# A further 128x512 mask product ahead of each bank of first scores in the attention's first two steps

### Which function is being tuned?

```python
scores = jnp.einsum('bqhd,bkhd->bhqk', q, k) / jnp.sqrt(jnp.float32(D))
causal = jnp.tril(jnp.ones((T, T), dtype=bool))
scores = jnp.where(causal, scores, jnp.float32(-1e+30))
p = jax.nn.softmax(scores, axis=-1)
y = jnp.einsum('bhqk,bkhd->bqhd', p, v).reshape(B, T, C)
```

### What was edited?

For each of the 12 banks of steps 0 and 1, a product of the identity with the full 512 columns of the mask is written to the bank ahead of its mask product, which starts the bank anew.

```diff
+            def keep_busy(n):
+
+                pe.matmul(ps[:, n % 2, :], ident_b[:], masks_b[:].rearrange("p k c -> p (k c)"), start=True, stop=True,
+                          skip_group_check=True)
+
             def both_scores(one, two, n):
 
                 g, r = n // 2, 1 - n % 2
                 if one:
                     pe.wait_ge(s_max.sem, s_max.done(one[0], n - 1))
+                    if two is None:
+                        keep_busy(n)
                     score_mask(n)
```

### What did one profiled run look like?

How to read it: one execution, slowest core, us unless ns; L and a number is a source line. 1 busy time by engine, 2 the same in 40 slices (tenths; PEclk the granted TensorE clock), 3 DMA queues, 4 the chain that set the end, 5 groups by cost and what they waited for, 6 DMA issues and landing times.

```text
span 676.0 us, 12608 instructions
## 1 busy us (share of the span) xinstructions
PE 525.8 (78%) x3786; PEld 298.8 (44%) x3787; DVE 408.1 (60%) x1087; ACT 320.4 (47%) x553; POOL 280.7 (42%) x320
## 2 busy tenths in 40 slices
PE   0757565865577769999999999997736899989994
PEld 0424453432334433344444444444636366555663
DVE  4257688899587777667877777742864322222221
ACT  1859576641245540455655555574212344433441
POOL 0335522653158870233444434454226166622222
PEclk9979786887877775599999999999965699999997
DMA  7000060000013565022231221104002233121200
GB/s 220 0 0 1 18 280 1 0 1 1 0 34 93 137 151 148 2 73 74 51 87 57 66 75 48 48 3 187 1 32 94 71 99 93 60 79 53 58 27 10
DMA packets 35656, 42.82 MB, mean 63 GB/s; under 512 B 6799, under 2 KB 29970, under 8 KB 34848
## 3 DMA queue, kind: packets, MB, share of 16 engines
q1 hardware_dynamic: 30272, 34.40, 17.6%
q0 software_dynamic: 2752, 6.32, 2.7%
q10 hardware_dynamic: 2592, 1.61, 0.8%
HBM read 24.44 MB, written 17.99 MB: 63 GB/s over the span
## 4 chain that ended last, share of the span: by engine, by line
PE 48%; issue 16%; DVE 14%; POOL 9%; SPq 4%; ACT 3%; DMA 2%; DVEq 2%; POOLq 0%; ACTq 0%
PE ps L1355 10%; PE ps L1261 7%; PE ps L1209 6%; PE ps L1371 4%; POOL XN L519 3%; PE ps L1229 3%; PE ps L1364 3%; PE ps L1143 3%; PE ps L1272 3%; SPq L386 2%; PE ps L1217 2%; POOL rv L501 2%; PE ps L1226 2%; SPq L407 2%; PE ps L1325 2%
## 5 line engine op out<-in xcount | busy, mean ns | idle before, releaser
L995 DVE TENSOR_REDUCE M<-ps 128x2 f32<-128x512 f32 (+1 forms) x192 | 125.9, 684 | 43.6 <-PE ps L1209 41.7
L730 ACT ACTIVATE Pt<-ps 128x1024 f32<-128x1024 f32 x96 | 98.1, 1025 | 76.0 <-PE ps L1217 75.2
L544 POOL TENSOR_SCALAR_AFFINE_SELECT Pt<-Pt 128x512 f32<-128x512 f32 (+1 forms) x96 | 75.5, 787 | 129.1 <-ACT Pt L730 129.1
L1098 DVE TENSOR_TENSOR gv<-tr,ps 128x512 f32<-128x512 f32 x38 | 26.1, 687 | 98.9 <-ACT tr L768 98.9
L1209 PE MATMUL ps<-stack_k,stack_q 48*128 48x256 bf16 (+1 forms) x512 | 82.1, 265 | 0.0
L1355 PE MATMUL ps<-stack_q,stack_k 128*128 x152 | 75.4, 620 | 1.8 <-ACT stack_k L762 1.8
L1217 PE MATMUL ps<-stack_q,stack_k 50*128 50x128 bf16 (+1 forms) x512 | 73.2, 254 | 0.0
L586 POOL DMA_INDIRECT out<-stack_k x38 | 37.5, 987 | 81.2 <-DVE stack_k L1108 79.6
L1261 PE MATMUL ps<-Pt,Vx 128*32 128x128 f32 (+1 forms) x1024 | 63.3, 342 | 4.9 <-ACT xs L721 4.0
L1178 PE MATMUL ps<-ga,W_qk 128*128 128x512 f32 x64 | 42.4, 822 | 21.4 <-DVE mix L964 17.3
L1130 PE MATMUL ps<-ident,xs 128*128 128x128 f32 x128 | 23.1, 311 | 33.0 <-ACT xs L662 17.1
(11 more groups left out here) (153 smaller groups left out, 993.2 us busy)
## 6 DMA issues: line engine op xcount, KB each, us to landing
qk_parts<-Pt SPq DMA_DIRECT2D x64, 96.0 KB, 2.2
stack_k<-sorted_rows SPq DMA_DIRECT2D x38, 128.5 KB, 2.1
stack_q<-qk_parts SPq DMA_DIRECT2D x32, 96.0 KB
stack_k<-qk_parts SPq DMA_DIRECT2D x32, 96.0 KB
sorted_rows<-stack_q SPq DMA_DIRECT2D x2, 1285.0 KB, 9.6
sorted_rows<-stack_q SPq DMA_DIRECT2D x2, 1156.5 KB, 7.1
X<-in_x SPq DMA_DIRECT2D x8, 256.0 KB, 7.5
stack_q<-qk_parts SPq DMA_DIRECT2D x32, 64.0 KB
```

Source lines behind the costliest of these rows:

```text
L544: pool.affine_select(part, part, pattern=[[0, 2 * nh], [1, P]], compare_op=ALU.is_ge, fill=zero, base=0, channel_multiplier=-1).then_inc(s ...
L730: nc.scalar.activation(Pt[:, (NG * u + g) % PTS, :].rearrange("p (k n) -> p k n", k=2), ps[:, 2 + 2 * (g % 2):4 + 2 * (g % 2), :], ACT.Exp ...
L995: dve.tensor_reduce(to, src, AX_X, ALU.max).then_inc(s_max.sem, 1)
```

### How long did it take before?

| | before |
|---|---|
| median of 3 runs | 676.74 us |
| lowest, highest | 668.24, 677.75 us |
| the profiled execution | 677.73 us, span 676.0 us |
| TensorE busy | 525.8 us (78%) |
| VectorE busy | 408.1 us (60%) |
| ScalarE busy | 320.4 us (47%) |
| mean granted TensorE clock | 0.871 |

### What did the forecast say?

The prediction took TensorE at its lower clock as the bound, VectorE close behind. With the products' cost hidden and half a microsecond to two saved on average, it summed 677 - 1.5 = 675.5 us, range 668 to 685 us.

### What happened to the run time?

The kernel now needs 2.9% more time.

The changed kernel takes 693.79 us (median of 4 runs, 691.11 to 695.07), the kernel before 675.15 us (4 runs, 668.24 to 677.75). The ratio is 1.0287, 95% interval 1.0202 to 1.0373: slower, and above the range of the prediction. The profiled execution took 693.66 us with a span of 690.7 us; that of before has a span of 676.0 us, so the two traces differ by 14.7 us. The medians differ by 18.6 us, or by 17.0 us against the median of 19 later runs of the kernel before (676.78 us): the profiled execution of the kernel before is at the slow end of its four, so the traces show the smaller difference.

The account below looks back on a forecast made before the run.

Parts of the forecast that it names:

- Which engine sets the pace: Steps 0 and 1: TensorE at clock 0.50 sets the pace, VectorE close behind; idle just 0.54 us before step 2.
- The price of a product: Steps 0 and 1: each of the 24 added products takes about 0.4 us of TensorE at the lower clock.
- The denser work brings the full clock back inside step 0: Step 0: full clock returns, a bank costs VectorE's 0.69 us, 24 products are hidden, step 1 ends some 3 us before 272 us.
- the likeliest case: Steps 0 to 2: products' cost hidden without a gain in step 2, half a microsecond to two saved on average, 675.5 us.
- The strongest way to be slower: Steps 0 and 1: clock stays 0.50, 22 of 24 products at 0.4 us push step 2 by 8 to 9 us, to 685.5 us.
- What the full clock in step 2 is worth: Step 2: some 16 us against about 10 us later at clock 1.00, so up to 7 us gained, 669 us in all.
- Nothing happens downstream: After step 2: its push of 8 to 9 us was carried to an end of 685.5 us, with no later loss named.
- Chances and range: Whole kernel: faster by over 2% 0.03, within 2% 0.93, slower by over 2% 0.04; range 668 to 685 us.

### Why was the prediction wrong?

The main cause of the measured outcome: TensorE's clock stays at 0.50 in spite of the products, each then costs its full array time of 0.43 us on an engine that sets the pace (8.67 us by the start of step 2), and the delay then brings a second spell at 0.50 behind the attention (6.55 us more). With 128 columns instead of 512 the bank grew by 0.11 us instead of 0.43 us, and the kernel took 680.6 us against 676.8 us for the kernel before, a difference within the noise (ratio 1.004, interval 0.9982 to 1.0098); with 16 further products that filled TensorE's waits at the end of the attention the changed kernel took 687.7 us instead of 693.8 us, and the layer behind ran at 1.00.

- **Which engine sets the pace**: right. TensorE at 0.50 was said to pace the banks (the PSUM banks of first scores, in steps 0 and 1, the attention's first two), with 0.5 us of slack ahead of step 2. The bank went from 0.86 to 1.29 us with VectorE's maximum unchanged at 0.69 us, and that slack was gone.
- **The price of a product**: right, 0.4 us was said and 0.43 us measured.
- **The denser work brings the full clock back inside step 0**: this is the step that failed. It was the likeliest case of the prediction, and the products were to be hidden in it. With one product per bank the clock was 0.50 from 252 to 300 us. With three products per bank it did not fall in the attention, and that kernel took 677.6 us, level with the kernel before. So more products can keep the clock; that they bring back a clock that has fallen, as the prediction had it, no run shows, and one per bank did neither. The rows of before could have warned: TensorE was recorded busy for 36.9 of the 37.5 us in which the clock stayed at 0.50 (252.6 to 290.1 us); more recorded work of the same kind was no reason to expect a rise.
- **The strongest way to be slower**: right as a mechanism, 8 to 9 us by the start of step 2 against 8.67 us measured, but taken as the unlikely case, and 685.5 us as its end, outside the prediction's own range of up to 685 us, is too low. The reason given for it, that scores filling 48 rows come between the products, was not tested.
- **What the full clock in step 2 is worth**: said to be up to 7 us, with about 10 us for a step at 1.00, which none of its rows showed. The steps at 1.00 that follow in the kernel before take 12.4 us. With three products per bank step 2 itself ran at 1.00 and took 11.1 us instead of 16.6 us, so the gain is 5.5 us.
- **Nothing happens downstream**: the prediction let a delay of the attention pass through to the end unchanged. It did not: the clock fell behind the attention and cost a further 6.55 us. A delay made on VectorE, which read each bank once more, with no product at all, had the same effect: the attention ended 3.4 us late and the kernel took 690.5 us against 676.8 us.
- **Chances and range**: 0.04 for slower by over 2%, and an upper end of 685 us, rested on two of these points: that the clock would come back, and that nothing would be added downstream.

Two things stay open. Why a delay moves the fall of the clock into the layer behind the attention is argued, not shown. In three traces the clock fell just behind the waits at the end of the attention: 0.2 us after the layer's first transpose in the changed kernel and with the delay on VectorE, where it stayed down for 24 us, and 0.8 us after it with the products in step 0 alone, where it was back within 4 us. In the kernel before, with three products and with 128 columns the same waits passed, and the clock stayed at 1.00 for 16 to 20 us more. So behind the same idle stretch the layer can lose nothing or 6.6 to 7.3 us, and no run set the instant on purpose. And whether three products keep the clock by the shorter wait at 250 us, or by the fuller stream behind it, was not separated.

The Trainium skill ("TensorE: Matmul & The Clock Gate", section "What's actually happening") says that the window in which TensorE's activity is watched runs free of the kernel, so that the point at which the clock changes varies from run to run. The spread of the kernel before, 669.5 to 681.7 us in 19 runs, fits that, but no run here isolates it.

### What carries over to other kernels?

Work added to keep TensorE's clock up can pay only if it does keep it; if not, it is paid in full at the lower clock. Here one product per bank cost 8.67 us by the start of step 2, and three cost 5 to 6 us there, which the full clock gave back behind it; even they made the kernel no faster. So try such filler in a large amount first, put it where the engine waits, and read the granted clock of the stretch, not the busy share. And look behind the place of a change for idle stretches at which the clock stands or falls: here a delay of some 9 us cost 6.6 us more there. Compare such lags from a common point of the program, as the layers ahead shift by over 3 us from one execution to the next.

### What did the runs show of the hardware that was not expected?

- A stretch can hold the full clock and yet not win it back. In the layer behind the attention TensorE was busy for 2.31 and 3.10 of 4 us at a clock of 1.00 in the kernel before, and it kept that clock; in the changed kernel it was busy for 2.73 of 3.4 us at 0.50, a larger share, for over 20 us, and did not rise. It is no rule: with the products in step 0 alone the clock fell at the same place (0.78 from 464 to 468 us, 0.79 from 468 to 472 us) and was 1.00 again from 472 us.
- Recorded busy time of 98% at 0.50 went on for 37.5 us in the kernel before (36.9 us busy) and for 47.8 us in the changed one (46.8 us busy) without a rise. The rise came in both within 2 us of the start of step 3. With the products in step 0 alone it came at 278.6 us, in the middle of step 2 and 8 us ahead of step 3, so the start of step 3 is not needed for it. What ends such a spell stays open.
- 48 more products of 128x512 than in the changed kernel made it 16.2 us faster (693.79 to 677.56 us, medians of 4 and 10 runs).
